# A fused graph network on one core: normalisation scalars moved to GpSimd, leaky relu as one ScalarE pass, projection lows from PSUM, new instruction order

## The edit

The epsilon and the negated mean of each half norm are computed by GpSimd in place of VectorE. ScalarE's pass with Prelu (slope 0.2) replaces the Relu pass, and the pass into wh1 and GpSimd's four additions per graph are gone. High and low parts of the projection Xp are both computed from PSUM with the bias, instead of from the copy in SBUF. The four engine lists and the table of PSUM banks are new; the lists begin at another point of the turn, so most numbers ahead of the names differ by one without a change of order. Cut out below are ScalarE's list and the bank table, and lines of declarations.

```diff
 ORDER = {
     "sync": """
-        0.out 4.LA 4.LX
+        3.LA 3.LX 0.out
     """,
     "gpsimd": """
-        1.n2.1 2.n1.0 2.n1.1 2.mask3 1.af2 1.af3 0.n4.0 3.xs0 3.xs1 2.z0 0.n4.1 2.z1 2.z2 2.z3 1.n3.0 1.n3.1
-        2.pL1 3.xb 2.pL3 3.whole0 3.mask0 3.whole1 3.mask1 3.whole2 3.whole3 3.mask2 2.af0 2.af1 2.n2.0
+        1.n2.1 1.af2 2.n1.0 1.af3 2.n1.1 2.mask3 0.n4.0 0.n4.1 3.xs0 3.xs1 1.n3.0 1.n3.1 2.pL1 2.pL3 3.whole0
+        3.whole1 3.whole2 3.mask0 3.mask1 3.whole3 3.mask2 2.af0 3.xb 2.n2.0 2.af1
     """,
     "vector": """
-        3.m3 4.g0.0 4.g0.1 3.rs 3.pL0 3.rdeg 2.vT0 2.vT1 3.pL2 3.wv0 3.wv1 2.Xl0 4.h0.0 4.h0.1 2.Xl1 3.y0 2.Xc0
-        4.s1.0 2.S0.0 2.S0.1 4.s1.1 2.S1.0 2.S1.1 3.y1 4.h1.0 2.S2.0 2.S2.1 2.Xc1 4.h1.1 3.er0 2.S3.0 2.S3.1
-        3.at0 4.s2.0 4.s2.1 2.S4.0 2.S4.1 3.n2.0 3.er1 2.S5.0 2.S5.1 3.at1 3.n2.1 2.S6.0 2.S6.1 4.a2.0 4.n1.0
-        4.a2.1 2.S7.0 2.S7.1 4.n1.1 3.zT0 3.zT1 2.T0 4.d0 2.T1 3.G0 2.n4.0 3.G1 4.d1 4.dg 2.n4.1 3.u0 3.ag0
-        3.n3.0 4.m0 5.aT0 5.aT1 5.aT2 5.aT3 4.m1 3.u1 3.ag1 3.n3.1 4.m2
+        2.er0 1.S2.0 1.S2.1 2.at0 2.n2.0 1.S3.0 1.S3.1 3.h1.1 1.S4.0 1.S4.1 2.er1 3.s2.0 1.S5.0 1.S5.1 3.s2.1
+        2.at1 1.S6.0 1.S6.1 2.n2.1 3.a2.0 3.n1.0 1.S7.0 1.S7.1 3.a2.1 3.n1.1 2.zT0 2.zT1 3.d0 1.T0 2.G0 3.d1
+        3.dg 2.G1 1.T1 1.n4.0 1.n4.1 3.m0 3.m1 2.u0 2.ag0 2.n3.0 4.aT0 4.aT1 4.aT2 4.aT3 3.m2 3.m3 2.u1 2.ag1
+        2.n3.1 3.rs 4.g0.0 3.pL0 4.g0.1 3.rdeg 2.vT0 2.vT1 3.wv0 3.pL2 3.wv1 2.Xl0 2.Xl1 4.h0.0 3.y0 4.h0.1
+        2.Xc0 4.s1.0 3.y1 4.s1.1 2.S0.0 2.S0.1 2.S1.0 2.S1.1 2.Xc1 4.h1.0
     """,
     "tensor": """
-        4.aT2 4.aT3 2.A1 4.a0.0 4.a0.1 2.vT0 2.vT1 4.w0.0 4.w0.1 2.Xp0 2.Xp1 3.at0 2.Xc0 2.Xn0 4.s1.0 2.Xn1
-        4.s1.1 2.S0 3.at1 2.S1 4.a1.0 2.Xc1 2.PV0 2.S2 4.a1.1 3.hp0 2.PV1 2.S3 4.s2.0 4.s2.1 2.PV2 2.S4 3.hp1
-        2.PV3 2.S5 4.a2.0 2.PV4 2.S6 4.a2.1 2.PV5 2.S7 3.zT0 2.PV6 5.aT0 3.zT1 2.T0 2.PV7 3.G0 2.T1 3.G1 3.A0
-        3.ag0 4.bc 3.ag1 5.aT1
+        1.S2 3.a1.1 1.PV1 1.S3 2.hp1 1.PV2 1.S4 3.s2.0 1.PV3 1.S5 3.s2.1 1.PV4 1.S6 3.a2.0 1.PV5 1.S7 3.a2.1
+        1.T0 2.zT0 2.zT1 1.PV6 1.PV7 2.G0 4.aT0 2.G1 1.T1 2.A0 3.bc 2.ag0 2.ag1 4.aT1 4.aT2 4.aT3 2.A1 4.a0.0
+        4.a0.1 2.vT0 2.vT1 4.w0.0 4.w0.1 2.Xp0 2.Xp1 3.at0 2.Xc0 3.at1 4.s1.0 4.s1.1 2.Xn0 2.Xn1 2.Xc1 2.S0
+        4.a1.0 2.S1 3.hp0 2.PV0
     """,
...
             def norm(i, q, src, dst, b):
 
                 half = slice(2 * q, 2 * q + 2)
-                pool.wait_ge(dve_ve[i].sem, dve_ve[i].at(b, q))
+                pool.wait_ge(dve_mv[i].sem, dve_mv[i].at(b, q))
+                pool.tensor_scalar(veps[i][:, half], mv[i][:, half, 1], LN_EPS, None, ALU.add).then_inc(pool_veps[i].sem, 1)
+                pool.tensor_scalar(nmean[i][:, half], mv[i][:, half, 0], -1.0, None, ALU.mult).then_inc(pool_nmean[i].sem, 1)
+                pool.wait_ge(pool_veps[i].sem, pool_veps[i].at(b, q))
                 pool.tensor_tensor(rstd[i][:, half], veps[i][:, half], mhalf[:, half], ALU.pow)\
                     .then_inc(pool_rstd[i].sem, 1)
+                pool.wait_ge(pool_nmean[i].sem, pool_nmean[i].at(b, q))
                 pool.wait_ge(pool_rstd[i].sem, pool_rstd[i].at(b, q))
...
                         .then_inc(pool_mask.sem, 1)
-                elif name[0] == "z":
-                    t = int(name[1])
-                    pool.wait_ge(act_wb.sem, act_wb.at(b, 0))
-                    pool.wait_ge(pool_mask.sem, pool_mask.at(b, t))
...
                     act.activation(yH[:, h, :], bank(f"at{h}"), ACT.Copy).then_inc(act_y.sem, 1)
-                elif name == "wb":
-                    act.wait_ge(pe_bc.sem, pe_bc.at(b, 0))
...
                     act.wait_ge(dve_d.sem, dve_d.at(b, 1))
-                    act.activation(E[:, t, :], bank("bc"), ACT.Relu, scale=1.0 - ALPHA, bias=w2col[:, t:t + 1])\
+                    act.activation(E[:, t, :], bank("bc"), ACT.Prelu, bias=w2col[:, t:t + 1], alpha=ALPHA)\
                         .then_inc(act_z.sem, 1)
...
                     g = int(name[2])
-                    act.wait_ge(act_Xp.sem, act_Xp.at(b, g))
+                    act.wait_ge(pe_Xp.sem, pe_Xp.at(b, g))
                     if b >= 1:
                         act.wait_ge(pe_S.sem, pe_S.at(b - 1, 7))
-                    act.activation(XpH[:, g, :], XpF[:, g, :], ACT.Copy).then_inc(act_Xh.sem, 1)
+                    act.activation(XpH[:, g, :], bank(f"Xp{g}"), ACT.Identity, bias=biasp[:, g:g + 1]).then_inc(act_Xh.sem, 1)
                 elif name[:2] == "Xc":
...
                     act.wait_ge(pe_Xn.sem, pe_Xn.at(b, 1))
-                    act.wait_ge(dve_Xl.sem, dve_Xl.at(b, 1))
                     act.activation(XpN[:, 2 * q:2 * q + 2, :], flat(bank(name)), ACT.Copy).then_inc(act_Xn.sem, 1)
...
                     dve.tensor_copy(wrow[:, 0, :], spare[:, 0:F]).then_inc(w_split, 1)
-                    dve.tensor_scalar(wrow[:, 1, :], spare[:, F:2 * F], 1.0 - ALPHA, None, ALU.mult).then_inc(w_split, 1)
+                    dve.tensor_copy(wrow[:, 1, :], spare[:, F:2 * F]).then_inc(w_split, 1)
...
-                dve.wait_ge(dve_mv[i].sem, dve_mv[i].at(b, q))
-                dve.tensor_scalar(veps[i][:, half], mv[i][:, half, 1], LN_EPS, None, ALU.add)
-                dve.tensor_scalar(nmean[i][:, half], mv[i][:, half, 0], -1.0, None, ALU.mult).then_inc(dve_ve[i].sem, 1)
 
             def step(name, b):
...
                     dve.wait_ge(act_z.sem, act_z.at(b, t))
-                    dve.wait_ge(pool_z.sem, pool_z.at(b, t))
+                    dve.wait_ge(pool_mask.sem, pool_mask.at(b, t))
                     dve.tensor_tensor_reduce(out=e, in0=e, in1=mask[:, t, :], scale=-1.0, scalar=3.0e38, op0=ALU.add,
                                              op1=ALU.min, accum_out=nmax[:, t:t + 1]).then_inc(dve_m.sem, 1)
...
                     g = int(name[2])
-                    low(XpL[:, g, :], XpF[:, g, :], XpH[:, g, :], act_Xh, dve_Xl, b, g)
+                    dve.wait_ge(act_Xh.sem, act_Xh.at(b, g))
+                    dve.scalar_tensor_tensor(out=XpL[:, g, :], in0=bank(f"Xp{g}"), scalar=biasp[:, g:g + 1],
+                                             in1=f32(XpH[:, g, :]), op0=ALU.add, op1=ALU.subtract).then_inc(dve_Xl.sem, 1)
                 elif name[:2] == "Xc":
```

More of the change, by code:

```diff
@@ L26 @@
     """,
     "scalar": """
[L28 to L32, removed]
+        1.Xn1 3.deg 1.S0.0 3.r1.0 1.S0.1 3.h1.0 1.Xc1 2.er0 2.ex0 1.S1.0 1.S1.1 3.r1.1 3.h1.1 1.S2.0 1.S2.1
@@ L33 @@
+        1.S3.0 2.er1 1.S3.1 2.ex1 1.S4.0 3.s2.0 1.S4.1 1.PV0 3.s2.1 1.S5.0 1.S5.1 1.S6.0 1.S6.1 1.S7.0 1.S7.1
+        2.zT0 2.zT1 2.G0 1.PV1 2.G1 3.z0 3.z1 2.A0 3.z2 4.xs0 4.xs1 3.z3 4.aT0 4.aT1 4.aT2 4.aT3 3.e0 3.e1 2.A1
+        3.e2 3.p0 3.e3 3.p1 4.g0.0 3.p2 3.p3 4.g0.1 2.vT0 2.vT1 3.wv0 3.wv1 4.r0.0 4.h0.0 2.Xp0 2.Xh0 2.Xp1
+        4.r0.1 2.Xh1 4.h0.1 3.y0 2.Xc0 4.s1.0 3.y1 4.s1.1 2.Xn0
     """,
     "vector": """
-        3.m3 4.g0.0 4.g0.1 3.rs 3.pL0 3.rdeg 2.vT0 2.vT1 3.pL2 3.wv0 3.wv1 2.Xl0 4.h0.0 4.h0.1 2.Xl1 3.y0 2.Xc0
@@ L53 @@
 BANK = {
[L54 to L64, removed]
@@ L65 @@
-    "at0": (2, (("dve_vT", 1, 1),)),
-    "Xc0": (3, (("act_r0", 1, -2), ("dve_u", 0, 0),)),
[L67 to L73, removed]
@@ L74 @@
-    "a1.0": (0, (("dve_s1", 1, 0),)),
-    "Xc1": (6, (("dve_S", 1, 0),)),
-    "PV0": (7, (("act_PV", 1, 1),)),
[L77 to L93, removed]
[9 rows of a table removed]
+    "S2": (2, (("dve_S", 3, 0),), (("act_r1", 0, -2), ("act_Xn", 0, 0),)),
@@ new lines @@
+    "a1.1": (1, (("dve_S", 3, 2), ("dve_y", 1, 1), ("act_r0", 0, 0),)),
+    "S3": (2, (("dve_S", 5, 0),)),
+    "hp1": (6, (("dve_Xc", 1, 1), ("dve_s1", 0, -1),)),
+    "S4": (2, (("dve_S", 7, 0),)),
+    "s2.0": (0, (("dve_er", 0, 1), ("dve_aT", 0, 0),)),
+    "S5": (2, (("dve_S", 9, 0),)),
+    "s2.1": (1, (("act_r1", 1, 0),)),
+    "PV1": (7, (("act_PV", 0, 0),)),
+    "S6": (2, (("dve_S", 11, 0),)),
+    "a2.0": (6, (("dve_er", 1, 1), ("dve_s1", 0, 0),)),
+    "S7": (0, (("dve_s2", 0, -2), ("dve_er", 0, -1), ("dve_S", 1, 0),), (("dve_s2", 1, -2), ("dve_S", 3, 0),), (("dve_S", 13, 0),)),
@@ new lines @@
+    "a2.1": (4, (("dve_S", 13, 2), ("dve_y", 0, 1), ("dve_aT", 2, 0),)),
[5 rows of a table added]
+    "G1": (2, (("dve_S", 15, 1), ("dve_aT", 1, -1),)),
+    "T1": (6, (("dve_T", 0, 0),)),
+    "A0": (1, (("dve_S", 15, 1), ("dve_s2", 1, -1),)),
+    "bc": (4, (("dve_a2", 1, 0),)),
+    "ag0": (3, (("dve_G", 0, 0),)),
+    "ag1": (6, (("dve_T", 1, 1), ("dve_a2", 0, -1),)),
+    "aT1": (2, (("dve_G", 1, 2), ("dve_aT", 1, 1),)),
+    "aT2": (4, (("act_z", 3, 1),)),
+    "aT3": (3, (("dve_u", 0, 2), ("dve_s1", 1, 1),)),
+    "A1": (0, (("dve_aT", 0, -2), ("dve_zT", 1, 0),)),
@@ new lines @@
+    "a0.0": (1, (("act_A", 0, 2), ("dve_s2", 1, 1),)),
+    "a0.1": (3, (("dve_aT", 3, 0),)),
+    "vT0": (2, (("dve_aT", 1, -2), ("dve_G", 1, 0),)),
+    "vT1": (6, (("dve_u", 1, 0),)),
+    "w0.0": (1, (("dve_g0", 0, 0),)),
+    "w0.1": (3, (("dve_g0", 1, 0),)),
```

(30 more changed lines are left out.)

## The computation

```python
def _layernorm(x, axis=-1, eps=1e-05):
    m = jnp.mean(x, axis=axis, keepdims=True)
    v = jnp.var(x, axis=axis, keepdims=True)
    return (x - m) / jnp.sqrt(v + eps)

# L0: three GCN layers, relu between them:  adj @ (x @ W) + b
# L1: graph attention
Wh = jnp.einsum('bsi,io->bso', hidden_state, W)
e = Wh @ a[:OUT_F, :] + jnp.swapaxes(Wh @ a[OUT_F:, :], 1, 2)
e = jax.nn.leaky_relu(e, negative_slope=0.2)
attention = jax.nn.softmax(jnp.where(adjacent_matrix > 0.5, e, -9e15), axis=1)
out = jax.nn.elu(jnp.einsum('bst,bto->bso', attention, Wh))
# L2: relu([x, (adj @ x) / max(deg, 1e-6)] @ W.T)
# L3: eight heads of 32
Xp = jnp.einsum('bnd,hdk->bhnk', X, Wp) + bp[None, :, None, :]
Xc = jnp.einsum('bhnk,hjk->bhnj', Xp, C)
attn = jnp.tanh(A[:, None] * jnp.einsum('bhnj,bhmj->bhnm', Xc, Xp))
out = jax.nn.relu(jnp.einsum('bhnm,bhmk->bhnk', attn, Xp))

x = _layernorm(x + L0(x, adj)); x = _layernorm(x + L1(x, adj))
x = _layernorm(x + L2(x, adj)); x = _layernorm(x + L3(x, adj))
```

## The kernel as it stood

| | kernel before |
|---|---|
| time, median of 3 | 1375.19 us |
| the profiled execution's own time | 1376.97 us |
| its span | 1375.2 us |
| TensorE (PE) busy | 1213.4 us, 88% |
| VectorE (DVE) busy | 1081.7 us, 79% |
| ScalarE (ACT) busy | 849.9 us, 62% |
| GpSimd (POOL) busy | 788.5 us, 57% |
| mean granted TensorE clock | 0.967 of full speed |
| chain that ended last | PE 43%, DVE 26%, POOL 19%, issue 9% |

### One profiled run, no edit

One profiled execution on the slowest core, in us unless ns is written; L12 is line 12 of the kernel. 1 busy time (PEld: TensorE's weight loads), 2 busy tenths in 40 slices (PEclk: granted clock), 3 DMA queues, 4 the chain that ended last, 5 costly groups with the idle time before them and its releaser, 6 DMA issues.

```text
span 1375.2 us, 23302 instructions
## 1 busy us (share of the span) xinstructions
PE 1213.4 (88%) x8470; PEld 921.8 (67%) x8470; DVE 1081.7 (79%) x2228; ACT 849.9 (62%) x1425; POOL 788.5 (57%) x729
## 2 busy tenths in 40 slices
PE   5678998989999998999999899999989899996864
PEld 4567667667776767777676777777677677765451
DVE  3458797897969789796978979697887969786755
ACT  2353766767566676756567675757667575764624
POOL 5238456593755658385555838565584846556221
PEclk8989999999999999999999999999999999998988
DMA  3100000100100010100001000100010010000000
GB/s 104 46 31 17 29 19 16 32 32 32 32 32 16 16 32 31 31 32 32 16 16 32 31 32 32 32 17 16 32 31 31 32 32 17 16 1 16 1 16 16
DMA packets 30769, 37.05 MB, mean 27 GB/s; under 512 B 4672, under 2 KB 22208, under 8 KB 30656
## 3 DMA queue, kind: packets, MB, share of 16 engines
q1 hardware_dynamic: 30656, 35.56, 8.1%
HBM read 27.17 MB, written 8.39 MB: 26 GB/s over the span
## 4 chain that ended last, share of the span: by engine, by line
PE 43%; DVE 26%; POOL 19%; issue 9%; ACT 1%; DMA 1%; POOLq 0%; DVEq 0%; SPq 0%
PE PS L813 31%; DVE attn L757 7%; POOL mask L380 6%; POOL x L347 6%; PE PS L955 6%; DVE stats L611 4%; POOL rstd L343 4%; PE PS L968 3%; POOL sL L357 2%; DVE el L662 2%; DVE zL L606 2%; PE PS L830 2%; DVE mv L615 1%; DVE x L763 1%; DVE x L640 1%
## 5 line engine op out<-in xcount | busy, mean ns | idle before, releaser
L757 DVE TENSOR_TENSOR attn<-PS,adjF 128x1024 f32<-128x1024 f32 x256 | 301.0, 1217 | 55.1 <-PE PS L955 55.0
L546 ACT ACTIVATE attn<-attn 128x1024 f32<-128x1024 f32 x256 | 267.0, 1054 | 94.4 <-DVE attn L757 88.5
L369 POOL TENSOR_TENSOR mask<-adjH,adjL 128x512 f32<-128x512 f32 x64 | 84.9, 1336 | 204.5 <-PE PS L813 201.9
L391 POOL TENSOR_TENSOR adjF<-adjH,adjL 128x512 f32<-128x512 f32 x64 | 86.7, 1364 | 193.4 <-DVE attn L757 192.1
L347 POOL TENSOR_SCALAR x<-x,nmean,rstd 128x256 f32<-128x256 f32 x256 | 180.8, 716 | 13.4
L343 POOL TENSOR_TENSOR rstd<-veps,mhalf 128x2 f32<-128x2 f32 x128 | 97.5, 762 | 126.2 <-DVE nmean L619 123.1
L968 PE MATMUL PS<-attn,A 128*32 128x512 f32 x1024 | 137.4, 609 | 4.2 <-ACT pvR L552 2.1
L374 POOL TENSOR_SCALAR mask<-mask 128x512 f32<-128x512 f32 x64 | 125.2, 1957 | 5.7
L813 PE MATMUL PS<-adjH,sH 128*128 128x512 f32 x256 | 106.1, 415 | 15.9 <-DVE adjL L606 14.4
L813 PE MATMUL PS<-adjL,sH 128*128 128x512 f32 x256 | 101.6, 397 | 0.0
L813 PE MATMUL PS<-adjH,sL 128*128 128x512 f32 x256 | 101.3, 396 | 0.0
(11 more groups left out here) (153 smaller groups left out, 3868.2 us busy)
## 6 DMA issues: line engine op xcount, KB each, us to landing
adjN<-in_adj SPq DMA_DIRECT2D x16, 1024.0 KB, 5.5
x<-in_x SPq DMA_DIRECT2D x16, 512.0 KB, 3.9
out<-x SPq DMA_DIRECT2D x16, 512.0 KB, 2.9
raw<-in_L_gnn_W SPq DMA_DIRECT2D x4, 256.0 KB, 7.0
raw<-in_L_gnn_W SPq DMA_DIRECT2D x1, 512.0 KB, 4.8
raw<-in_L_gnn_Wp SPq DMA_DIRECT2D x2, 128.0 KB, 5.2
bias<-in_L_gnn_b SPq DMA_DIRECT2D x1, 128.0 KB, 4.5
raw<-in_L_gnn_C SPq DMA_DIRECT2D x8, 4.0 KB, 1.7
```

The source lines that it names most:

```text
L391: pool.tensor_tensor(adjF[:, m, :], f32(adjH[p][:, m, :]), f32(adjL[p][:, m, :]), ALU.add)\
L546: act.activation(a[:], a[:], ACT.Tanh).then_inc(act_S.sem, 1)
L757: dve.tensor_tensor(attn[(2 * i + j) % 4][:], PS[:, first:first + 2, :], adjF[:, m:m + 1, :].broadcast_to([P, 2, N]), ALU.mult).then_inc(d ...
```

## On the chip

The edit saved 3.6% of the run time.

The changed kernel takes 1327.3 us (median of 4 runs, 1325.64 to 1327.65) beside 1376.18 us for the kernel before on the same chip: ratio 0.9643, 95% interval 0.9623 to 0.9663, so 3.6% or 48.9 us faster.

A forecast was written before the change was run, and what follows sets the result against it. TensorE, busy 88% of the span, was taken as nearly the bound. Gains of 1.5, 0.7 and 0.5 us per graph over 16 graphs make 43 us, less perhaps 8 for the new order: 1340 us, between 1308 and 1380.

The forecast's parts named there:

- 43 us from the operations: Whole run: 1.5, 0.7 and 0.5 us per graph, together 2.7 us, times 16, claimed as saved before the give-back.
- The additions stand directly ahead of the second half of norm 3: GpSimd's 64 mask additions, 5.9 us per graph, claimed to precede the half norm that ends TensorE's 2.72 us gap.
- 1.5 us per graph from the norm 3 gap: TensorE's 2.72 us wait for norm 3's scaled rows from GpSimd, claimed to shrink by 1.5 us per graph.
- TensorE's clock behind the gap, 0.7 us per graph: About ten matmuls behind the norm 3 gap lose some 2 us to a slower clock; 0.7 us per graph claimed back.
- The new order gives back perhaps 8 us: Whole run: the new engine order was claimed to lose perhaps 8 of the 43 us saved.
- VectorE's shorter chain, 0.5 us per graph: VectorE loses two small operations per half norm, in the chain in several norms; claimed gain 0.5 us per graph.
- The small operations on GpSimd at a third of the power's 0.76 us: GpSimd gains 16 small operations per graph, likelier a third of at most 12 us, so its sum roughly stays.
- The way to a slower time: Small GpSimd operations cost nearly 0.76 us, half norms come 1.0 us later, another gap opens: 1390 us; chance of slower 0.15.
- The projection's lows from PSUM: The projection's low parts were claimed to leave one copy earlier, off TensorE's costliest waits; no size given.

## Review

### Why the prediction was right in its time and wrong in part of its path

The change made the kernel 48.9 us faster, from 1376.18 to 1327.3 us. The main cause: the removal of GpSimd's four mask additions per graph, together with an order of GpSimd's list in which that time is of use. Neither does it alone. With the changed operations in the old order the kernel took 1367.6 us (-8); with the new order and the additions and VectorE's small operations as before it took 1387.2 us (+12); with both, 1327.3 us. In the new order with the small norm operations left on VectorE, the additions and what goes with them cost 42.3 us (1387.2 against 1344.9 us). The additions were never taken out of the old order by themselves.

- **Time and direction: as forecast, in part by luck.** 1340 us was forecast, 1308 to 1380 as the range. Put were 43 us from the operations and 8 us given back by the new order; measured were 8 us from the operations in the old order and 40 us from the new order on top of them. That the two sums lie near each other, 35 and 49 us, is luck.
- **"The additions stand directly ahead of the second half of norm 3", so their removal shortens TensorE's gap: the step that failed.** The trace has three of them directly ahead of norm 3's first half, and a second wait ran beneath them: the store of the previous graph's rows, which norm 3 overwrites. It takes 2.9 us from the end of norm 4, and the three additions (4.24 us) covered it. When only the operations were changed, GpSimd stood idle for that store, 47.3 us in all against 3.0 us before, and TensorE's gap did not shrink: its wait for norm rows was 60.3 us in all against 52.0 us, and 3.15 us in most steady graphs against 2.72 us. One swap in GpSimd's list, norm 4's second half ahead of the two operations that make the low parts of x, starts the store sooner and fills the wait with those lows: 1367.6 to 1349.8 us, and TensorE's wait for norm rows fell to 27.6 us. That took the relief to where it counts. When the additions were put back into the changed kernel, where the lows of x fill that wait, the kernel took 84.9 us longer.
- **1.5 us per graph from the norm 3 gap: right in size, though not by the removal alone.** In the steady graphs the gap went from 2.72 to 1.15 us. TensorE's wait for norm rows over the whole run fell only from 52.0 to 34.9 us, as 18.6 us of what is left come after the last steady turn. Nor does this wait set the time by itself: with the new order and the additions it was 18.8 us, and the kernel took 1387.2 us, as TensorE waited for VectorE's lows of the adjacency instead (46.5 us, before 14.4 us).
- **TensorE's clock behind the gap, 0.7 us per graph: right as an average.** The graph it was read from is not typical: of twelve steady turns before, seven showed a granted clock of 0.98 with TensorE busy for about 74.7 us, and five showed 1.00 with 73.5 us, behind the same gap of 2.72 us. That is 0.7 us per graph. The changed kernel's steady turns all show 1.00, with TensorE busy for 73.0 us.
- **"The new order gives back perhaps 8 us": wrong in sign.** With the changed operations it brings 40 us (1367.6 to 1327.3). GpSimd's list alone, with the other engines' lists as before, gives 1311.5 us: 17.8 us from the swap, 21.8 us from a later pass of the bias, 16.5 us from the rest. Until it was moved, the pass that adds the bias to x held up a small VectorE operation (2.37 us in place of 0.16 us), and with it TensorE. The new lists of the other engines and the new banks cost 15.8 us; the turn is the same with them (75.2 against 75.3 us), so the loss lies outside the steady turns, about 5 us ahead of them and 12 us behind, and what in the lists makes it was not isolated.
- **VectorE's shorter chain, 0.5 us per graph: too small in the new order.** With the small operations put back on VectorE in the changed kernel it took 1344.9 us, so their move brings 17.6 us, 1.1 us per graph. It isn't a gain by itself: with GpSimd's additions still there, in the new order, the same move costs 25 us (1387.2 to 1412.2), and TensorE's wait for norm rows from GpSimd rises with it from 18.8 to 60.9 us.
- **The small operations on GpSimd at a third of the power's 0.76 us: near, a little low.** They took 0.32 and 0.29 us, about two fifths of it, 77.5 us in all. GpSimd's sum did not stay, it fell from 788.5 to 731.3 us: besides the additions its scaled rows went from 716 to 600 ns each. With the small operations back on VectorE they took 696 ns, so in the new order without the additions most of this went with the move. The way to a slower time, each half norm 1.0 us later, needed GpSimd operations of 0.76 us and did not come.
- **The projection's lows from PSUM** were in all seven runs and never tried alone; the trace of the changed kernel shows TensorE waiting for them for 0.2 us with its matmuls and 1.0 us with its weight loads, in all.

### What to carry to other kernels

Before you take work off an engine, look for the second wait beneath it: work that stands between a buffer's store and its next use may cost nothing until it is removed, and then something useful has to be moved into its place. Put what releases a store (the last write of the buffer) ahead of work that nobody waits for. Where VectorE and GpSimd run side by side, keep GpSimd's long passes away from VectorE's small operations on the critical path, however small those are.

### What the runs showed of the hardware

A VectorE operation on 128 x 4 numbers took 0.16 us with GpSimd idle and 2.37 us when it began inside a GpSimd pass of 2.86 us; it ended with that pass to 0.03 us. In the changed kernel, too, it takes 1.08 us in nearly every steady graph, as it begins inside the first of two shorter GpSimd passes (2.54 us together). The Trainium skill has this on its page "SBUF — State Buffer", section "Who interferes with whom": VectorE in a two-port mode, which a tensor_scalar can enter, shares a port pair with GpSimd, and whoever issues first holds the pair for the whole instruction while the other is blocked in full. The trace agrees: GpSimd's pass began 0.52 us ahead of the operation that took 2.37 us. That the operation was in a two-port mode is not shown here. The blocked time is booked as the VectorE operation's own duration (2092 ns on average, with 0.0 us idle before it), not as a wait of VectorE. Not every GpSimd pass holds the operation up: in the kernel before it began at 622.54 us inside a pair of GpSimd's row passes (621.42 to 623.04 us) and took 0.16 us. That pair took 1.62 us, where one at 612.00 us took 1.10 us, so here GpSimd may have been the one that was held up; no run tests it.

TensorE's granted clock did not follow from the length of this gap alone. In the kernel before, a gap of 2.72 us ahead of 623.11 us was followed by eight matmuls of 0.56 to 0.63 us (granted clock 0.88 from 620 to 634 us), and a gap of 2.72 us ahead of 861.78 us by matmuls of 0.39 us (1.00 from 859 to 873 us).

Prelu took the time of Relu and no further table load: 693 ns a pass against 688 ns for the Relu pass before, from ScalarE's groups in the changed kernel:

```profile
L477 ACT ACTIVATE E<-PS,w2col 128x512 f32<-128x512 f32 x64 | 42.5, 693 | 57.2 <-PE PS L881 57.2
...
L432 ACT ACT_TABLE_LOAD x1 | 1.3, 1283 | 0.7 <-PEq L987 0.7
```

The one load of 1283 ns serves the whole run, tanh, exp and Prelu together.
